# One-hots from 16-bit operands with two positions innermost, and a changed order of work at each layer's start

### Which function is being tuned?

```python
def cond(x, k, w, u, tf):                    # k is also v
    decay = exp(-exp(w)) * (0.5 + 0.5 * tf)
    ek = exp(minimum(k, 30)); ekv = ek * k
    nf, df = scan(decay, ekv), scan(decay, ek)              # forwards in time
    nb, db = scan_reversed(decay, ekv), scan_reversed(decay, ek)
    euk = exp(minimum(u + k, 30))
    num, den = nf + nb - ekv + euk * k, df + db - ek + euk
    return sigmoid(x) * num / maximum(den, 1e-8) * (0.8 + 0.2 * tf)

def moe(r):                                  # one expert's product shown; forms differ by layer
    t = normed(r)                            # layers 0 and 1: divided by the root mean square
    vals, idx = top_k(t @ gate_w, K)         # experts, K: 16, 4 | 8, 2 | 16, 2 | 8, 2
    G = weights_of(vals)                     # softmax over the chosen
    out = sum over chosen e of G[e] * (f(x_e @ w_gate[e]) * (x_e @ w_up[e])) @ w_down[e]
    return out (+ shared expert, layers 2 and 3; layer 0 adds its input r)

for layer in range(4):
    x = x + moe(cond(x, fside, fside, w[layer], u[layer], cond_512))
```

### Which lines change?

`lo_hot` and `hi_tok` are laid out with two positions (tokens' choices) innermost, and the values that they are compared with (`slot_h`, `iota2`, `iota_row2`) are float16 with the same pairs, where they were float32 before. TensorE reads every second element in the map products. The first product of a layer's block 0 is placed ahead of block 1's transposes. In layer 0, x + r comes behind the selectors and waits until gather 0 has landed. The scan loads of the next layer wait until gather 1 has landed. `keep_warm` adds 32 and 6 small products beside the transposes of layer 0's last two pairs, ScalarE does layer 1's squares between its sigmoids and copies, and the zeros live in `s1`.

```diff
@@ -119,7 +119,7 @@
         PAIRS = 8
         NB = max(l.cols for l in L)
         sg = route[:, 0:NT * D].rearrange("p (j d) -> p j d", j=NT)
-        lo_hot = route[:, 0:NT * D].bitcast(F16).rearrange("p (n s) -> p n s", s=P)
+        lo_hot = route[:, 0:NT * D].bitcast(F16).rearrange("p (m s w) -> p m s w", s=P, w=2)
         xT = route[:, NT * D:2 * NT * D].rearrange("p (h c n) -> p h c n", h=PARTS, c=C)
         acc1 = route[:, NT * D:2 * NT * D].rearrange("p (j d) -> p j d", j=NT)
         g_sb = route[:, 2 * NT * D:3 * NT * D].rearrange("p (j d) -> p j d", j=NT)
@@ -146,8 +146,9 @@
         ones = sb("ones", [P, P], BF16)
         ones_row = sb("ones_row", [P, 16])
         iota_row = sb("iota_row", [P, NB])
-        iota16 = sb("iota16", [P, P], F16)
-        zero = sb("zero", [P, D // 2])
+        iota2 = sb("iota2", [P, P, 2], F16)
+        iota_row2 = sb("iota_row2", [P, NB, 2], F16)
+        zero = s1[:, 384:512]
         tok = sb("tok", [P, NT])
         spare = sb("spare", [P, 1])
         mod32 = sb("mod32", [P, 1])
@@ -184,8 +185,9 @@
         rstd = sb("rstd", [P, NT])
         slot_i = sb("slot_i", [P, 3, 32], I32)
         row32 = slot_i[:, 0, 0:1]
-        slot_f = sb("slot_f", [P, 3, 32])
-        plus = slot_f[:, 0, 0:LAYERS * C * B]
+        slot_f = sb("slot_f", [P, 32])
+        plus = slot_f[:, 0:LAYERS * C * B]
+        slot_h = sb("slot_h", [P, 3, 32], F16)
         mask = sb("mask", [P, NT, 16], BF16)
         count_i = sb("count_i", [P, 2, 16], I32)
         count_f = sb("count_f", [P, 3, 16])
@@ -359,12 +361,12 @@
...
-                sp.dma_start(rows(acc_dram[l][0][N:ROWS, :], D // 2), wide(zero[:, :], 1, 2)).then_inc(s_zeroed[l], 16)
+                sp.dma_start(rows(acc_dram[l][0][N:ROWS, :], D // 2), wide(zero, 1, 2)).then_inc(s_zeroed[l], 16)
...
@@ -443,6 +445,8 @@
                 sp.wait_ge(s_emap, l + 1)
                 if l == 0:
                     sp.wait_ge(s_kept, 16 * LAYERS)
+                second = ly.first + 1
+                sp.wait_ge(s_gat[second % RING], (second // RING + 1) * 16)
                 load_made(Pair(l + 1, 0))
                 if ly.shared:
                     sp.wait_ge(s_shmm, shared_base(l) + NT)
@@ -476,19 +480,20 @@
...
-            pool.memset(zero[:, :], 0.0).then_inc(s_zero, 1)
+            pool.memset(zero, 0.0).then_inc(s_zero, 1)
-            pool.iota(iota16[:, :], pattern=[[1, P]], base=0, channel_multiplier=0, allow_small_or_imprecise_dtypes=True).then_inc(s_const, 1)
+            pool.iota(iota2[:, :, :], pattern=[[1, P], [0, 2]], base=0, channel_multiplier=0, allow_small_or_imprecise_dtypes=True).then_inc(s_const, 1)
+            pool.iota(iota_row2[:, :, :], pattern=[[1, NB], [0, 2]], base=0, channel_multiplier=0, allow_small_or_imprecise_dtypes=True).then_inc(s_const, 1)
-            pool.wait_ge(s_const, 9)
+            pool.wait_ge(s_const, 10)
...
@@ -560,7 +565,7 @@
 
         @block.tensor
         def _(pe):
-            pe.wait_ge(s_const, 11)
+            pe.wait_ge(s_const, 12)
 
             def transpose_pair(q):
                 bank = ps[2 + q.p % 2] if q.l == 0 else g_ps
@@ -572,6 +577,11 @@
                         mm = pe.transpose(bank[:, (2 * i + j) * P:(2 * i + j + 1) * P], nd[q.l][q.p][:, 0, i, :].rearrange("p (t s) -> p s t", s=2)[:, j, :], ident[:, :])
                 mm.then_inc(s_gtr, 1)
 
+            def keep_warm(n):
+
+                for _ in range(n):
+                    pe.matmul(y_ps[1][:, 0:2 * P], iota2[:, 0:P // 2, :].rearrange("p s w -> p (s w)"), iota2[:, :, :].rearrange("p s w -> p (s w)"), start=True, stop=True)
+
             def keep_busy(n):
 
                 for _ in range(n):
@@ -644,7 +654,9 @@
                     logits(0)
                     logits(1)
                     transpose_pair(Pair(0, 2))
+                    keep_warm(32)
                     transpose_pair(Pair(0, 3))
+                    keep_warm(6)
                     transpose_x(2)
                     transpose_x(3)
                     logits(2)
@@ -686,7 +698,8 @@
                 for ch in range(JK // PAIRS):
                     pe.wait_ge(s_hot, sum(NT * y.K for y in L[:l]) // PAIRS + ch + 1)
                     for n in range(ch * PAIRS, (ch + 1) * PAIRS):
-                        mm = pe.matmul(map_ps[:, 0:R], lo_hot[:, n, :], hi_tok[:, n * R:(n + 1) * R], start=(n == 0), stop=(n == JK - 1))
+                        hi2 = hi_tok[:, n // 2 * 2 * R:(n // 2 + 1) * 2 * R].rearrange("p (r w) -> p r w", w=2)
+                        mm = pe.matmul(map_ps[:, 0:R], lo_hot[:, n // 2, :, n % 2], hi2[:, :, n % 2], start=(n == 0), stop=(n == JK - 1))
                 mm.then_inc(s_hotu, 1)
                 if l < 2:
                     keep_busy(12)
@@ -762,10 +775,12 @@
                         up_expert = expert(r)
                     if r >= 3:
                         down_expert = expert(r - 3)
-                    if r + 1 < ly.nb:
+                    if 0 < r < ly.nb - 1:
                         transpose_in(r + 1)
                     if r < ly.nb:
                         up(r, up_expert)
+                    if r == 0:
+                        transpose_in(1)
                     if 2 <= r < ly.nb + 2:
                         transpose_act(r - 2)
                     if r >= 3:
@@ -857,12 +872,19 @@
                 F, H = ly.first, ly.H
                 if l:
                     sigmoid(l, 0)
-                    for h in range(1, PARTS):
-                        sigmoid(l, h)
-                        copy_xT(l, h - 1)
-                    copy_xT(l, PARTS - 1)
+                    sigmoid(l, 1)
+                    copy_xT(l, 0)
+                    if l == 1:
+                        squares(1, range(0, 2))
+                    sigmoid(l, 2)
+                    copy_xT(l, 1)
+                    sigmoid(l, 3)
+                    if l == 1:
+                        squares(1, range(2, 4))
+                    copy_xT(l, 2)
+                    copy_xT(l, 3)
                 if l == 1:
-                    squares(1, range(NT))
+                    squares(1, range(4, NT))
                 base = shared_base(l)
 
                 def shared_function(j):
@@ -916,6 +938,8 @@
                     shared_steps(l, 1, NT + 2, shared)
                     sc.wait_ge(*act_made(l, NT - 1))
                 sc.wait_ge(s_emap, l + 1)
+                for m in range(LAYERS if l == 0 else 0):
+                    sc.wait_ge(s_zeroed[m], 16 * 4)
 
                 def copy_in(r):
 
@@ -1092,7 +1116,7 @@
             for c in range(C):
                 mark = ve.tensor_scalar(gw[1][:, c, :], gw[1][:, c, :], rscale[:, c:c + 1], None, ALU.mult)
             mark.then_inc(s_const_dve, 1)
-            ve.wait_ge(s_const, 11)
+            ve.wait_ge(s_const, 12)
             link(ve.tensor_scalar(row32, row32, 31, None, ALU.bitwise_and))
             link(ve.tensor_copy(mod32[:, :], row32))
             phases(3, 3, PHASES)
@@ -1189,14 +1213,14 @@
                 pos3 = pos_ps[:, 0:NT * E].rearrange("p (j e) -> p j e", j=NT)
                 link(ve.scalar_tensor_tensor(ahead[:, :, 0:E], wide(firsts, 1, NT), float(P), pos3, ALU.mult, ALU.add))
                 link(tt(prod4, hot4, wide(ahead[:, :, 0:E], 2, K), ALU.mult))
-                link(ve.reduce_sum(slot_f[:, 0, 0:JK], prod3, axis=AX.X))
-                link(ve.tensor_copy(slot_i[:, 0, 0:JK], slot_f[:, 0, 0:JK]))
+                link(ve.reduce_sum(slot_f[:, 0:JK], prod3, axis=AX.X))
+                link(ve.tensor_copy(slot_i[:, 0, 0:JK], slot_f[:, 0:JK]))
                 ve.tensor_scalar(slot_i[:, 1, 0:JK], slot_i[:, 0, 0:JK], P - 1, None, ALU.bitwise_and)
                 link(ve.tensor_scalar(slot_i[:, 2, 0:JK], slot_i[:, 0, 0:JK], 7, None, ALU.arith_shift_right))
-                link(ve.tensor_copy(slot_f[:, 1:3, 0:JK], slot_i[:, 1:3, 0:JK]))
-                lo, hi = slot_f[:, 1, 0:JK], slot_f[:, 2, 0:JK]
-
-                row3 = slot_f[:, 0, 0:JK].rearrange("p (j k) -> p j k", j=NT)
+                link(ve.tensor_copy(slot_h[:, 1:3, 0:JK], slot_i[:, 1:3, 0:JK]))
+                lo, hi = slot_h[:, 1, 0:JK], slot_h[:, 2, 0:JK]
+
+                row3 = slot_h[:, 0, 0:JK].rearrange("p (j k) -> p j k", j=NT)
                 link(tt(row3, wide(tok[:, :], 2, K), lo.rearrange("p (j k) -> p j k", j=NT), ALU.subtract))
                 ve.wait_ge(s_v, weighted)
                 link(ve.reduce_sum(small[:, 2, :], chosen, axis=AX.X))
@@ -1208,14 +1232,15 @@
                     ve.wait_ge(s_xinw, 64)
                 if l == 1:
                     ve.wait_ge(s_sq, NT * 2)
-                tv = slot_f[:, 0, 0:JK]
+                tv = slot_h[:, 0, 0:JK]
+                twos = lambda m, ns, n: wide(m[:, ns].rearrange("p (m w) -> p m w", w=2), 2, n)
                 for n in range(0, JK, PAIRS):
                     ns = slice(n, n + PAIRS)
-                    hi3 = hi_tok[:, n * R:(n + PAIRS) * R].rearrange("p (n r) -> p n r", r=R)
```

(18 more changed lines are left out.)

### Where does the old version spend its time?

How to read it: one execution, slowest core, us unless ns; L and a number is a source line. 1 busy time by engine, 2 the same in 40 slices (tenths; PEclk the granted TensorE clock), 3 DMA queues, 4 the chain that set the end, 5 groups by cost and what they waited for, 6 DMA issues and landing times.

```text
span 788.7 us, 10868 instructions
## 1 busy us (share of the span) xinstructions
PE 643.6 (82%) x2684; PEld 391.3 (50%) x2705; DVE 407.2 (52%) x832; ACT 299.1 (38%) x780; POOL 358.8 (45%) x282
## 2 busy tenths in 40 slices
PE   0033669999999985889997987889999999999991
PEld 0032335656666642455555544555555656656660
DVE  6996937676777335567825455557044111212221
ACT  3324534555555431344435434445334222222220
POOL 4200136878877503267750416778504103444332
PEclk9999879999999998899999989999989999999996
DMA  7991664656655463588755457777495101323216
GB/s 264 433 298 47 237 211 68 162 122 144 133 123 116 89 217 86 115 254 236 207 67 200 117 159 189 167 198 160 58 411 165 47 20 30 54 41 48 41 21 186
DMA packets 65928, 117.23 MB, mean 149 GB/s; under 512 B 13248, under 2 KB 43424, under 8 KB 64720
## 3 DMA queue, kind: packets, MB, share of 16 engines
q1 hardware_dynamic: 42064, 83.18, 30.8%
q0 software_dynamic: 23808, 33.35, 24.3%
HBM read 80.63 MB, written 35.87 MB: 148 GB/s over the span
## 4 chain that ended last, share of the span: by engine, by line
PE 35%; DMA 9%; POOL 6%; issue 6%; DVE 3%; ACT 2%; SPq 1%; ACTq 0%; POOLq 0%; DVEq 0%
PE ps L731 15%; PE ps L754 7%; PE ps L615 5%; POOL acc_dram L536 4%; DMA xg<-xin_dram,idx_map 4%; DMA acc_dram<-yb,idx_map 3%; PE ps L632 3%; POOL xg L527 2%; DMA route<-acc_dram 2%; PE ps L712 2%; PE ps L742 2%; DVE route L1006 1%; PE ps L598 1%; SPq L396 1%; PE ps L624 1%
## 5 line engine op out<-in xcount | busy, mean ns | idle before, releaser
L536 POOL DMA_INDIRECT acc_dram<-yb,idx_map x124 | 204.1, 1646 | 207.6 <-ACT yb L969 163.8
L731 PE MATMUL ps<-arena,tT 128*128 x588 | 269.3, 589 | 0.6
L527 POOL DMA_INDIRECT xg<-xin_dram,idx_map x124 | 132.4, 1068 | 70.1 <-issue 34.4
L754 PE MATMUL ps<-arena,aT 128*128 (+1 forms) x588 | 154.8, 388 | 0.0
L731 PEld LDWEIGHTS ps<-arena,tT 128*128 128x128 f32 x588 | 109.8, 198 | 79.3 <-issue 71.1
L754 PEld LDWEIGHTS ps<-arena,aT 128*128 128x128 f32 (+1 forms) x588 | 100.5, 192 | 19.6 <-issue 11.3
L941 ACT ACTIVATE s<-ps 128x256 f32<-128x256 f32 (+2 forms) x124 | 50.3, 406 | 152.3 <-PE ps L731 152.3
L1006 DVE TENSOR_TENSOR act<-s,ps 128x176 f32<-128x176 f32 (+2 forms) x85 | 40.0, 471 | 120.7 <-ACT s L941 85.1
L969 ACT ACTIVATE yb<-ps,xg 128x256 f32<-128x256 f32 x124 | 58.8, 474 | 99.7 <-PE ps L754 92.9
L712 PE MATMUL ps<-ident,xg 128*128 128x128 f32 x248 | 51.7, 292 | 38.4 <-DMA xg<-xin_dram,idx_map 24.8
L742 PEld LDWEIGHTS ps<-ident,act 128*128 128x128 f32 (+1 forms) x294 | 39.1, 139 | 57.5 <-issue 52.3
(11 more groups left out here) (161 smaller groups left out, 710.2 us busy)
## 6 DMA issues: line engine op xcount, KB each, us to landing
arena<-in_w SPq DMA_DIRECT2D x18, 768.0 KB, 6.1
arena<-in_w SPq DMA_DIRECT2D x4, 3072.0 KB, 20.0
arena<-in_w SPq DMA_DIRECT2D x17, 480.0 KB, 6.8
route<-exp_dram SPq DMA_DIRECT2D x24, 256.0 KB, 4.8
arena<-in_w SPq DMA_DIRECT2D x1, 6144.0 KB, 20.7
xin_dram<-route SPq DMA_DIRECT2D x16, 256.0 KB, 2.5
exp_dram<-arena SPq DMA_DIRECT2D x4, 1024.0 KB, 7.0
acc_dram<-x_sb SPq DMA_DIRECT2D x4, 1024.0 KB, 4.9
```

Of the source, the lines that this page charges most:

```text
L527: pool.indirect_dma_start(out=xg[:, q, 0:ly.row], out_offset=None, in_=xin_dram[l], in_offset=bass.IndirectOffsetOnAxis(ap=idx_map[:, r:r ...
L536: pool.indirect_dma_start(out=acc_dram[l][q], out_offset=bass.IndirectOffsetOnAxis(ap=idx_map[:, r:r + 1].bitcast(U32), axis=0), in_=yb[:, ...
L731: mm = pe.matmul(to[:, 0:w], tT[:, g % 2, c, :], W[l][:, bass.ds(e, 1), w1_at(c) + o:w1_at(c) + o + w].rearrange("p o n -> p (o n)"), star ...
L754: mm = pe.matmul(y_ps[g % 2][:, 0:D], aT[0:w, g % 2, j, :], W[l][0:w, bass.ds(e, 1), w2_at(j):w2_at(j) + D].rearrange("p o n -> p (o n)"), ...
```

### How long did it take before?

| of the kernel before | us |
|---|---|
| median of 3 runs | 792.86 |
| the profiled execution's own time | 790.45 |
| its span in the profile | 788.7 |
| TensorE busy | 643.6 (82%) |
| VectorE busy | 407.2 (52%) |
| ScalarE busy | 299.1 (38%) |
| GpSimd busy | 358.8 (45%) |
| layer 0: last logits products start | 72.09 |
| layer 0: the four one-hot rounds' last products start | 87.36, 89.44, 91.51, 93.58 |
| layer 0: `idx_map` starts; first gather starts | 94.73; 95.31 |
| layer 0: `emap` ready; x + r; selectors end | 97.25; 97.17 to 99.44; 100.64 |
| layer 0: block 0's transposes; block 1's transposes; first product | 100.85; 106.30; 107.20 |
| layer 1: one-hots start; `idx_map`; block 0's, block 1's transposes; first product | 304.11; 307.99; 313.00; 315.46; 315.94 |

### What was predicted before the run?

The prediction took the uncovered routers and first gathers of layers 0 and 1 as the bound where the change acts. Gains of 9 us (layer 0), 3.5 (layer 1) and 0.5 (layers 2 and 3) made 792.9 - 13 = 780 us, range 773 to 788.

### Faster or slower?

The kernel now needs 0.97% less time.

| | before | after |
|---|---|---|
| median of 20 runs each, us | 790.2 (785.1 to 802.6) | 784.8 (774.0 to 792.2) |
| profiled execution's own time; span | 790.45; 788.7 | 784.15; 782.4 |
| TensorE, VectorE, ScalarE, GpSimd busy, us | 643.6, 407.2, 299.1, 358.8 | 647.6, 399.4, 298.8, 359.9 |

The ratio after to before is 0.9903, 95% interval 0.9874 to 0.9932: 7.7 us faster, within 2.3 us. The ratio leaves out the slow runs, those more than 1.5% above the fastest of their kernel; the medians over all 20 runs differ by 5.4 us. 780 us had been forecast, with a range of 773 to 788.

A forecast was written before the change was run, and what follows sets the result against it.

The forecast's parts named there:

- One-hots at about half the time: VectorE's one-hot rounds in the routers, with 16-bit operands: about 4 us off layer 0, 1.5 us off layer 1.
- The warm TensorE, 1.3 us of the logits: Layer 0's router: warm TensorE takes perhaps 1.3 us off the last logits, 3.59 us for 16 small products.
- Layer 0 behind `idx_map`: Layer 0's first blocks: block 0 need not wait for the second gather; products start at about 97 us, not 106.3.
- Earlier gathers share the DMA engines with the stores: Layer 0's start: 4 MB of exponentials, stored until about 97 us, leave about 97 us with the faster one-hots.
- Layer 0's loop keeps what it is given: Layer 0's block loop keeps the gain of some 9 us, as TensorE is busy 152.94 of 156 us there.
- Layer 1, 3.5 us: Layer 1: one-hots 1.5 us, squares 1.2, first product about 1.5; loop partly held by scatters and DMA, so 3.5 counted.
- the danger: Later scan loads hold VectorE and first blocks 3 to 5 us in three layers; with full-time one-hots, about 795 us.
- Layers 2 and 3, 0.5 us of gain: Layers 2 and 3 together give 0.5 us; one-hots gain nothing there, as the shared expert's products fill TensorE meanwhile.

### Why the forecast held in its range and came out 5 us too large

The forecast was 13 us of gain to 780 us; measured were 7.7 us (ratio 0.9903, 0.9874 to 0.9932; 784.8 us). The chance of 0.78 stood on "faster by over 1%"; the 0.97% measured lie just under that, where 0.19 stood, and the interval reaches to both sides. That the time lies 3 us inside the range of 773 to 788 us is luck in part: the forecast started from 792.9 us, the median of 3 runs, and 20 runs gave 790.2 us. With the same 13 us off the lower start the range would have ended at 785.3 us. The main cause of the gain is two things of like size, each found from kernels with and without it. The one-hots with 16-bit operands make 3.7 us (mean of four pairs from -0.03 to -0.89%, give or take 2.2), and the new order at the layers' starts makes 3.5 us (give or take 2.2); the warming products make nothing that could be told from zero (0.4 us slower, give or take 2.2). Taken from the medians of all runs, the one-hots make 2.8 us, the order 3.8 us, and the warming products cost 0.8 us. By stage the forecast counted 9 us for layer 0, 3.5 for layer 1 and 0.5 for layers 2 and 3 together; between the two profiled executions layer 0 became 6.2 us shorter and layer 1 1.8 us, and layers 2 and 3 together 1.4 us longer.

- **One-hots at about half the time: right, and in size.** 1218 ns fell to 684 ns and 551 to 350 ns; layer 0's `idx_map` came 3.9 us earlier by it, layer 1's 1.5 us. With the one-hots changed alone the third block's product in layer 0 started 4.2 us earlier. For the total 5.5 us were counted. The Trainium skill, in "VectorE: DVE Perf Modes", section "Mode 2×_1P — pack two bf16 into one 32-bit read", asks for 16-bit operands with neighbours in memory; two positions innermost give just that where a broadcast value would have had step 0. The trace agrees: the same 1024 elements, 1218 and 684 ns. The kernel before had both 32-bit values and a broadcast innermost, and no run changes one without the other.
- **The warm TensorE, 1.3 us of the logits: the local step right, its worth not shown.** In the changed kernel the last 16 logits products took 2.05 us in place of 3.59, and the one-hots began 1.7 us earlier. In four of the five other kernels with the same warming products they took 1.96 us, but in one 3.60 us, and the four pairs with and without them differ in sign (-0.42, +0.44, -0.15, +0.31%).
- **Layer 0 behind `idx_map`: the step that failed.** With x + r (the sum of 2.27 us on VectorE that starts layer 0's accumulator) behind the first gather and the first product ahead of block 1's transposes, the start of the products was put at about 99 us in place of 106.3 before any gain of the one-hots, and at 97 us with it. (106.3 us is where block 1's transposes start; the first product behind them started at 107.2 us.) So 9 us were counted for layer 0, some 5.3 of them (one-hots and logits) ahead of `idx_map` and 3.7 behind it. Measured: the first product at 99.8 us, the third block's product 6.3 us earlier than before, and the layer ended 6.2 us earlier, not 9. From `idx_map`, the map of tokens to blocks, to the third block's product it is 18.9 us before and 18.2 us after: 0.7 us gained where 3.7 were counted. Two things took the rest.
  - The first is gather 0. It landed at 97.7 us in the changed kernel, and also at 97.7 us in the kernel with the new order and the old one-hots, where `idx_map` came 3.9 us later. So from `idx_map` to block 0's transposes it is 8.7 us in place of 6.1. That gives back 2.6 of the 3.3 us that the new order gained from there to the third product (9.5 us in place of 12.8).
  - The second is that the first product's start is not what the layer keeps. With the new order and the old one-hots the first product started at 99.3 us, 7.9 us earlier, but the third only 2.6 us earlier, of which 1.7 us are the logits. The price of x + r was moved and not removed: it waits for gather 0 and then met the issue of gather 2 (2.89 us in place of 0.95), whose landing at 105.9 us TensorE awaited for 4.4 us. The longer issue is 1.9 us of that. The first product filled time that stood idle anyway. One wait was followed to its end, and the next wait behind it was not asked for.
- **Earlier gathers share the DMA engines with the stores: right, and dearer than put.** The forecast let 2 us of the earlier `idx_map` through to the first product; none came through. Gather 0 landed 8.0 us after its issue in the changed kernel; with the four 1 MB stores of exponentials held back until it was there it took 3.5 us. But that gained nothing: the first product came 4.7 us earlier, the third 0.9 us later, and VectorE waited 3.6 us for the scan data, which came late. The total was 0.9945 of before, no better than with the stores sent at once.
- **Layer 0's loop keeps what it is given: right.** TensorE was busy 152.94 of 156 us before and after, and the layer ended 6.2 us earlier.
- **Layer 1, 3.5 us (1.5 one-hots, 1.2 squares, about 1.5 for the first product, less something for a loop held in part): right in part.** The profiled executions have 1.8 us.
  - The one-hots gave their 1.5 us. The new place of the squares gave 1.0 to 1.2 us where TensorE was fast: the router took 26.4 us with the old place and 25.2 and 25.4 us with the new one, and with the old one-hots 27.0 and 27.1 against 25.9 us.
  - The first product's place is not what helped the layer's start. What did is what the forecast had named as the danger, that the next layer's scan loads come later: with the scan loads waiting, block 1's rows were there 4.7 us after `idx_map`, with them sent at once 7.9 us after it, and the third product came 9.2 us after `idx_map` with block 1's transposes first, 9.6 to 11.8 us with the first product ahead, and 13.1 to 14.7 us where the loads did not wait.
  - How much of this the layer keeps is open. From `idx_map` to its end it took 103.9 us before and 100.4 us after. In the five traces in which the loads waited and the first product stood ahead it took 100.2 to 102.5 us, with the loads waiting and the old order of block 1 104.0 us, with neither 103.9 to 108.4 us.
  - In the changed kernel's profiled run 1.7 us were lost ahead of `idx_map`: the granted clock fell to 0.50 from 282 us on, and the last 16 logits products took 3.42 us in place of 1.91. In the traces with the new place of the squares the router took 28.7 to 29.5 us with these products slow and 25.2 to 25.9 us with them fast; with the old place one trace had them slow and took 26.3 us all the same.
- **Layers 2 and 3, 0.5 us of gain: none seen, and wrong in sign behind layer 3's `idx_map`.** From there on layer 3 takes 173.6 to 173.8 us with the first product ahead and 172.7 to 173.0 us with block 1's transposes ahead, in all ten traces. There no gather is awaited, and the new order only adds a wait of 0.57 us for ScalarE's copy. In layer 2 the changed kernel's trace is 3.6 us longer from `idx_map` on (133.9 us against 130.3). All five traces with the first product ahead lie between 130.7 and 134.1 us, the five others between 130.2 and 132.7 us, so that most of it is not tied to the order. The two layers' routers were 2.9 us shorter in the changed kernel's trace, which the forecast did not count and no pair of kernels explains.

Settled is where the one-hots' gain comes from and that the order behind `idx_map` gives little in layer 0. The order's parts were not timed one by one: that the scan loads' wait is what helps layer 1's start is read from traces, not from a pair of timed kernels that differ in that wait alone. Why the clock falls in layer 1's router in some executions stays open.

### What carries over to other kernels?

Where an elementwise operation has 32-bit operands and a broadcast innermost, use 16-bit values and put two positions innermost, so that each operand has two neighbours to give: here the two together were 1.6 to 1.8 times as fast, and TensorE read every second element at no cost that showed. When a blocking operation is moved behind an event, look at which transfer or issue it will meet there, and follow at least the second and third tile; the first tile's start is no measure. Background loads that wait until a stage's first gathers have landed can help its start, as in layer 1 here, if their data is not needed sooner than they then land: in layer 0 loads that came late behind held-back stores made VectorE wait 3.6 us.

### What did the runs show of the hardware?

- A gather's issue on GpSimd took 0.95 us alone, 2.02 us when VectorE's selectors (1.27 us) ran at its side, 2.3 to 3.1 us with x + r (2.29 us), and 3.49 us with both. The Trainium skill, "SBUF — State Buffer", section "SBUF: two separate sides", says that the two engines share a port pair, which a GpSimd instruction or a VectorE instruction of certain kinds takes for its whole length while the other engine blocks; the rows agree with this, but no run here tells the port from another cause.
- The first indirect gather of 128 rows landed 3.5 us after its issue began with the DMA engines 9% busy (88 to 94 us, stores held back), and 8.0 us after it while 4 MB of stores kept them full (share 1.01 from 88 to 98 us).
- In the kernels without warming products the granted clock reads 1.00 from 66 to 84 us, though 16 logits products took 3.6 us there, as against 1.9 us in a fast stretch. The column did not tell of that slow stretch; the mean of one matmul did. Means of the clock over a run are thus not to be compared between kernels with and without those products.
